# Four layers of graph network and experts: picked rows collected by their readers, transposed hidden from the first matmul, and outputs scattered directly

## The chip, the cores and the metric

The kernel runs on one core of a Trainium2 chip. The metric is the device time of one execution in microseconds, the median of the runs shown. Engines are called by their names: TensorE (PE in the profile, PEld its weight loads), VectorE (DVE), ScalarE (ACT), GpSimd (POOL), SyncE (SP, which here only starts DMAs).

## The reference

A graph of 3125 nodes with 256 features each passes through four layers; a layer is a graph convolution and then an FFN, both added to the node rows. What matters here are the FFNs and the last convolution:

```python
# FFN of layer 1 (here "sw"): one expert of 8 by argmax, capacity-limited, relu, y * prob
# FFN of layer 2 ("mo"): two experts of 8 for each node
xn = layernorm(x) * gamma + beta;  logits = xn @ Wr + br
top_vals, top_idx = top_k(logits, 2);  w = softmax(top_vals)
for e in range(8):
    h = gelu(xn @ W1[e] + b1[e])          # 256 -> 512
    y = y + (h @ W2[e] + b2[e]) * w_full[..., e, None]   # 512 -> 256
x = x + y
# graph convolution of layer 3, twice (256 -> 128, relu, 128 -> 256)
h = layernorm(x) @ W1;  msg = h[s] * (dinv[s] * dinv[d]);  out = segment_sum(msg, d) + b
# FFN of layer 3 ("top"): one expert of 8 for each node
H = gelu(xf @ W1 + b1)                    # 256 -> 1024, shared by the experts
probs = softmax(H @ Wg + bg);  assign = argmax(probs)
out = probs[:, assign] * (H @ Wd[assign] + bd[assign]);  x = x + out
```

## The kernel before

Nodes lie 128 to a tile, 25 tiles and a spare; `g.x` holds all node rows in SBUF. The other big buffers are `g.xn`, `g.acc` ("edge_sums") and `g.acct` ("edge_sums_turned"), each as large as all node rows or twice so, and they serve whatever stage runs. The program is a list of blocks, one after the other, with all engines meeting at a block's end. Inside a block each engine has its own straight list of instructions, and semaphores order them; there is no scheduler.

**Routing and experts.** An FFN with experts first computes logits and sorts: `route` (L1648) gives every node a slot in tiles of 128 that belong to one expert each, and writes the slot lists `r.take` and `r.put`, and the expert of each tile. The experts' block then loops over tiles: GpSimd gathers the tile's rows with an indirect DMA (`take_rows`, L1867), TensorE multiplies with the weights of the tile's expert (a register selects them), GpSimd scatters the finished rows to a table in HBM, `r.back` (`put_rows`, L1871). `collect_rows` (L1874) is a block of its own behind it: SyncE loads the table back in pieces of four tiles (L1887), and VectorE adds each picked row times its weight to the node row (L1911); with two picks there are two tables and 52 such adds. After the last FFN the same block also stores the node rows to the output (L1894, L1895).

**Second layer's experts** (`layer2_ffn`, L2264): 28 pairs of tiles. TensorE's order for a pair is: turn the next pair's rows (L2331, L2332), turn the hidden values of this pair (L2352), first layer of the next pair (L2342, 128x512 results with nodes on partitions), second layer of this pair (L2364). ScalarE lifts the turned rows with gamma and beta (L2389) and takes the Gelu (L2395); VectorE adds the first bias (L2411), copies the turned hidden values out of PSUM (L2418), and adds the second bias (L2428).

**Last convolution** (`Front` at L2984, `count_products` at L3230): the sum over edges is a product with a matrix of edge counts in bf16, which GpSimd places in HBM, one DMA for 128 edges (`place_counts`, L152), beside other work of earlier stages. `COUNTED` says how many are placed where. `Front` computes the statistics of all tiles (L3093, L3096), turns and projects the 25 tiles (L3023, L3033), scales them (L3132) and splits each value into three bf16 parts (L2969 to L2981) in five chunks of five tiles. Then follow the count products (L3273): 25 steps of three parts, seven banks each; SyncE streams in one 836 KB block of counts for each step (L3258). In the profile they are called sum 1; a second such sum follows for the second convolution.

**Last FFN** (`layer3_ffn`, L2447): 16 pairs of tiles; TensorE turns the gathered hidden rows (L2664) and multiplies them with the expert's weights (L2677), VectorE adds the bias (L2722), GpSimd puts the tile.

## Time and profile before

| | |
|---|---|
| median of 3 runs | 4245.36 us (4243.87 to 4262.36) |
| profiled execution | 4245.99 us, its span 4244.3 us |
| TensorE busy | 3174.4 us, 75% of the span |
| VectorE busy | 2021.9 us, 48% |
| GpSimd busy | 2012.1 us, 47% |
| ScalarE busy | 1135.5 us, 27% |
| DMA | 555.13 MB, mean 131 GB/s |
| second FFN's experts and their collecting block | 3264 to 3543 and 3543 to 3579 us |
| front of the last convolution, sum 1 | 3579 to 3618, 3618 to 3723 us |
| last FFN's experts, closing block | 4066 to 4214, 4214 to 4244 us |

Times count from the start of the span. An engine that is idle between two instructions shows what ended the wait in brackets behind the row; "issue" there means that the profile shows nothing that it waited for. Busy shares over the whole span mix stages of different kinds, so the stages in the last three rows are what to look up.

### The profile page before, as it was taken

What the parts mean: (1) busy time and instruction counts of PE and PEld (TensorE: products, weight loads), DVE (VectorE), ACT (ScalarE), POOL (GpSimd) and SP (SyncE); (2) the same over time, 40 slices, a digit from 0 to 9 for tenths busy, and PEclk for the clock granted to TensorE, in tenths of its full rate; (3) what the DMA queues carried; (4) which work ended last, traced back from release to release, by engine and by line L of the source; (5) the groups of instructions that cost most, each with busy time, mean ns of one, the idle gap of its engine ahead of it and who ended that gap; (6) DMA issues with size and microseconds to landing.
All of it is one profiled execution on the core that took longest, in us unless ns stands there. A gap on an engine that the chain in (4) does not pass through costs nothing. (4 is left out here: it accounts for less than half of the span.)

```text
span 4244.3 us, 48160 instructions
## 1 busy us (share of the span) xinstructions
PE 3174.4 (75%) x14638; PEld 2206.0 (52%) x14661; DVE 2021.9 (48%) x4826; ACT 1135.5 (27%) x2521; POOL 2012.1 (47%) x2030
## 2 busy tenths in 40 slices
PE   4787777985888888539976786327975985998966
PEld 3665565773545444329953553113553653545756
DVE  6555556934666666789971333000015335123332
ACT  3444442221222222239951110000012222012310
POOL 5666664664555555575556553771035551200032
PEclk8889988897888888769987898557987997999978
DMA  5444442003777766736632215003404113443444
GB/s 174 156 154 159 158 159 84 17 13 115 205 195 197 200 195 193 249 120 199 197 114 88 93 63 194 23 15 106 151 1 160 55 50 129 162 171 106 147 127 136
DMA packets 288588, 555.13 MB, mean 131 GB/s; under 512 B 62353, under 2 KB 184661, under 8 KB 287702
## 3 DMA queue, kind: packets, MB, share of 16 engines
q1 hardware_dynamic: 207046, 396.42, 28.4%
q0 software_dynamic: 81296, 155.63, 13.3%
q8 instruction: 130, 2.13, 0.2%
q14 instruction: 116, 0.95, 0.1%
HBM read 377.18 MB, written 174.69 MB: 130 GB/s over the span
## 5 line engine op out<-in xcount | busy, mean ns | idle before, releaser
L1296 PE MATMUL bank<-layer_gnn_h_nodes,layer_gnn_s_onehot_t 128*128 x1664 | 558.4, 465 | 96.3 <-DVE layer_gnn_s_onehot_t L1317 54.0
L152 POOL DMA_INDIRECT edge_counts<-repeats,count_cell x416 | 408.1, 981 | 353.8 <-SPq L2891 221.1
L161 POOL DMA_INDIRECT edge_weights<-shares,share_cell x416 | 459.4, 1104 | 242.8 <-PE bank L1574 104.6
L1248 POOL DMA_INDIRECT layer_gnn_s_rows<-gat_rows,src_cols x416 | 403.6, 970 | 346.1 <-DMA kept_rows<-layer_gnn_s_rows 204.8
L534 POOL DMA_INDIRECT layer_gnn_sum_rows<-xn_rows,src_cols x416 | 419.7, 1009 | 207.2 <-issue 103.0
L2860 PE MATMUL bank<-layer_gnn_b_weights,xn_nodes 128*128 128x391 f32 x768 | 301.2, 535 | 209.1 <-issue 176.4
L1296 PEld LDWEIGHTS bank<-layer_gnn_h_nodes,layer_gnn_s_onehot_t 128*128 128x128 f32 x1664 | 323.1, 216 | 196.5 <-issue 121.7
L2860 PEld LDWEIGHTS bank<-layer_gnn_b_weights,xn_nodes 128*128 128x128 f32 x768 | 156.0, 203 | 353.9 <-issue 228.5
L598 PE MATMUL bank<-layer_gnn_sum_onehot,layer_gnn_sum_rows 128*128 128x256 f32 x832 | 303.8, 449 | 11.6 <-issue 10.7
L1306 ACT ACTIVATE layer_gnn_s_enc<-bank 128x256 f32<-128x256 f32 x416 | 154.3, 384 | 587.0 <-PE bank L1289 367.1
L1325 DVE TENSOR_TENSOR layer_gnn_s_mix<-bank,layer_gnn_s_enc 128x256 f32<-128x256 f32 x416 | 175.8, 423 | 251.0 <-PE bank L1296 142.0
L2943 DVE TENSOR_TENSOR x_nodes<-x_nodes,bank 128x256 f32<-128x256 f32 x25 | 10.4, 417 | 551.0 <-PE bank L2921 520.7
L1573 PE MATMUL bank<-layer_gnn_w_onehot,layer_gnn_w_part 128*128 128x256 f32 x832 | 251.0, 384 | 16.2 <-DVE layer_gnn_w_part L1618 14.8
L3273 PE MATMUL bank<-layer_gnn_gcn_sum_counts,layer_gnn_parts 128*128 128x512 bf16 (+1 forms) x1027 | 211.2, 365 | 10.1 <-DVE layer_gnn_parts L2981 7.4
L623 ACT ACTIVATE layer_gnn_sum_onehot<-layer_gnn_sum_dist,ones 128x384 f32<-128x384 f32 x208 | 126.3, 608 | 331.1 <-PE bank L599 173.7
L599 PEld LDWEIGHTS bank<-layer_gnn_sum_onehot,layer_gnn_sum_rows 128*128 128x128 f32 x832 | 181.8, 219 | 48.2 <-issue 16.9
L599 PE MATMUL bank<-layer_gnn_sum_onehot,layer_gnn_sum_rows 128*128 128x128 f32 x832 | 184.1, 304 | 9.4 <-issue 9.3
L2167 PE MATMUL bank<-layer_ffn_e_w,layer_ffn_e_ht 128*128 128x256 f32 x512 | 129.4, 413 | 71.7 <-DVE layer_ffn_e_y L2223 60.2
L1317 DVE TENSOR_TENSOR layer_gnn_s_onehot_t<-layer_gnn_s_dst_across,edge_sums 128x256 f32<-128x256 int32 x416 | 172.9, 416 | 4.5 <-DMA layer_gnn_s_edge_attr<-attr_parts 4.5
L1574 PEld LDWEIGHTS bank<-layer_gnn_w_onehot,layer_gnn_w_part 128*128 128x128 f32 x832 | 159.3, 191 | 21.9
L610 ACT ACTIVATE layer_gnn_sum_dist<-iota_row,ayer_gnn_sum_minus_local 128x128 f32<-128x128 f32 (+1 forms) x416 | 166.0, 446 | 15.7 <-DVE ayer_gnn_sum_minus_local L632 9.8
L1332 DVE TENSOR_REDUCE layer_gnn_alpha<-layer_gnn_s_mix 128x8 f32<-128x256 f32 x416 | 169.7, 408 | 0.0
(645 smaller groups left out, 5936.0 us busy)
## 6 DMA issues: line engine op xcount, KB each, us to landing
kept_rows<-layer_gnn_s_rows SPq DMA_DIRECT2D x104, 512.0 KB
layer_gnn_w_rows<-kept_rows SPq DMA_DIRECT2D x104, 512.0 KB
edge_weights<-layer_gnn_sum_zeros SPq DMA_DIRECT2D x108, 400.0 KB
layer_gnn_b_weights<-edge_weights SPq DMA_DIRECT2D x54, 782.0 KB
layer_gnn_gcn_sum_counts<-edge_counts SPq DMA_DIRECT2D x50, 836.0 KB
layer_gnn_s_dst_across<-in_dst_row SPq DMA_DIRECT2D x104, 256.0 KB
edge_counts<-layer_gnn_no_edges SPq DMA_DIRECT2D x25, 836.0 KB, 8.4
layer_ffn_e_w<-in_l1f_w SPq DMA_DIRECT2D x16, 1024.0 KB
```

The lines of the kernel that those rows point to most:

```text
L152: nc.gpsimd.indirect_dma_start(g.counts, bass.IndirectOffsetOnAxis(ap=g.cell[:, sent(t):sent(t) + 1].bitcast(U32), axis=0), g.repeats[:, s ...
L161: nc.gpsimd.indirect_dma_start(g.weights, bass.IndirectOffsetOnAxis(ap=g.share_cell[:, sent(t):sent(t) + 1].bitcast(U32), axis=0), g.share ...
L534: nc.gpsimd.indirect_dma_start(rows[:, t % U, :], None, table, bass.IndirectOffsetOnAxis(ap=g.srcc[:, t:t + 1].bitcast(U32), axis=0)).then ...
L598: nc.tensor.matmul(sums(p)[:, c, :], rows[:, t % U, c * P:(c + 1) * P], onehot[:, p % 4, P:3 * P], start=True, stop=False)
L599: last = nc.tensor.matmul(sums(p)[:, c, 0:P], rows[:, (t - 1) % U, c * P:(c + 1) * P], onehot[:, p % 4, 0:P], start=False, stop=True)
L1248: nc.gpsimd.indirect_dma_start(rows[:, t % U, :], None, htable, bass.IndirectOffsetOnAxis(ap=g.srcc[:, t:t + 1].bitcast(U32), axis=0)).the ...
L1296: last = nc.tensor.matmul(g.ps[4 + t % 4][:, 0:D + HEADS], onehot_t[:, t % 4, k, :], hflat[:, ds(w * AW + (k * AW + HEADS), D + HEADS)], s ...
L1317: nc.vector.tensor_tensor(onehot_t[:, t % 4, :, :], dst[:, t // Q % PARTS, t % Q * P:(t % Q + 1) * P].unsqueeze(1).to_broadcast([P, 2, P]) ...
L1325: nc.vector.tensor_tensor(mix[:, t % 4, :], g.ps[4 + t % 4][:, 0:D], enc[:, t % 4, :], ALU.mult).then_inc(mixed, 1)
L1573: nc.tensor.matmul(sums(p)[:, c, :], part[:, p % 4, 1, c * P:(c + 1) * P], onehot[:, p % 4, P:3 * P], start=True, stop=False)
L2860: last = nc.tensor.matmul(g.ps[4 * c + j][:, 0:w], rows, weights[:, i % S, j * w:(j + 1) * w], start=(s == 0), stop=(s == WT - 1))
L3273: last = nc.tensor.matmul(g.ps[b][:, 0:cells(b)], parts[:, k, s * P:(s + 1) * P], counts[:, s % S, b * 512:b * 512 + cells(b)], start=(s = ...
```

## The change

It has four parts.

- **A.** In the first layer's FFN the 97 counts that GpSimd places beside the experts are spread over seven of the eight experts instead of all eight.
- **B.** In the second layer's experts the first layer uses the weights as the stationary operand and the turned rows as the moving one, so hidden values come out with the hidden index on partitions and needn't be turned. [...] The first bias becomes one column for each 128 hidden values, added with a broadcast. `turn_hidden` and `copy_hidden` go.
- **C.** The collecting block behind them goes. `Front` loads the picked rows itself in seven chunks (tiles 0, 3, 6, 10, 13, 17, 21 to 25), VectorE adds them tile by tile and takes the statistics, and only tiles 0 to 2 are projected ahead of the count products; the others are turned and multiplied between groups of count products, in bank 7.
- **D.** The last FFN's gate stores the node rows to a table in HBM; GpSimd also gathers each tile's node rows; VectorE adds weight times result to them; GpSimd scatters the sums to the output. For this the routing carries each slot's weight (`weighs=True`). The closing block goes.

```diff
@@ layer1_ffn
-                first_of = lambda e: COUNTED[0] * e // E
+                first_of = lambda e: COUNTED[0] * min(e, E - 1) // (E - 1)
@@ layer2_ffn, TensorE
                 def first_layer(i):
-                    nc.tensor.reg_load(own, r.expert[0:1, ds(2 * i, 2)])
                     for s in range(2):
                         t = 2 * i + s
-                        e = nc.tensor.snap(own[s], min_val=0, max_val=E - 1)
-                        pe.wait_ge(xt_ready, t + 3)
-                        pe.wait_ge(biased, t + 1)
-                        for c in range(2):
-                            last = nc.tensor.matmul(g.ps[2 + s][:, :], xt[:, s, c * P:(c + 1) * P], w1[:, c, ds(e * H2, H2)],
-                                                    start=(c == 0), stop=(c == 1))
+                        pe.wait_ge(xt_ready, t + 1)
+                        pe.wait_ge(w1_staged, t + 1)
+                        if t >= 2:
+                            pe.wait_ge(biased, t - 1)
+                        for f in range(NC):
+                            for c in range(2):
+                                last = nc.tensor.matmul(g.ps[2 + s][:, f * P:(f + 1) * P], staged[:, s, c, f * P:(f + 1) * P], xt[:, s, c * P:(c + 1) * P],
+                                                        start=(c == 0), stop=(c == 1))
                         last.then_inc(hidden, 1)
...
                 for i in range(0, PAIRS - 1):
-                    turn_rows(i + 1)
-                    turn_hidden(i)
                     first_layer(i + 1)
+                    if i + 2 < PAIRS:
+                        turn_rows(i + 2)
                     second_layer(i)
@@ layer2_ffn, ScalarE: lift_rows(i + 1), then for pair i
-                        act.wait_ge(biased, t + 3)
-                        nc.scalar.activation(h[:, s, :], h[:, s, :], ACT.Gelu).then_inc(active, 1)
+                        act.wait_ge(biased, t + 1)
+                        if t >= 2:
+                            act.wait_ge(product, t + 1)
+                        nc.scalar.activation(ht[:, s, :], h[:, s, :], ACT.Gelu).then_inc(active, 1)
@@ layer2_ffn, VectorE
+                def stage_w1(i):
+                    nc.vector.reg_load(own, r.expert[0:1, ds(2 * i, 2)])
+                    for s in range(2):
+                        t = 2 * i + s
+                        e = nc.vector.snap(own[s], min_val=0, max_val=E - 1)
+                        if t >= 2:
+                            dve.wait_ge(hidden, t - 1)
+                        nc.vector.tensor_copy(staged[:, s, :, :], w1[:, :, ds(e * H2, H2)]).then_inc(w1_staged, 1)
...
                 for i in range(1, PAIRS):
                     add_bias(i)
+                    if i + 1 < PAIRS:
+                        stage_w1(i + 1)
                     finish(i - 1)
-                    copy_hidden(i)
-        collect_rows(nc, g, "mo", r, 2, [g.acc, g.acct[:, :, :].rearrange("p c n -> p (c n)").rearrange("p (t d) -> p t d", d=D)])
@@ Front
+        self.cuts = (0, 3, 6, 10, 13, 17, 21, ST)
+        self.turn_at = {2 * (t - self.cuts[1]): t for t in range(self.cuts[1], ST)}
+    def between(self, pe, s, k):
+        q = 3 * s + k
+        if q - 1 in self.turn_at:
+            self.multiply(pe, self.turn_at[q - 1])
+        if q in self.turn_at:
+            self.turn(pe, self.turn_at[q])
...
+        for c, (lo, hi) in enumerate(self.chunks):          # ScalarE
             act.wait_ge(self.aggr, hi)
             nc.scalar.activation(g.rstd[:, lo:hi], g.mv[:, lo:hi, 1], ACT.Sqrt, bias=g.eps[:, 0:1]).then_inc(self.root, 1)
+            for t in range(lo, hi):
+                act.wait_ge(self.turned, t + 1)
...
+        for c, (lo, hi) in enumerate(self.chunks):          # VectorE
+            nxt = list(range(hi, self.cuts[c + 2])) if hi < ST else []
+            invert(c)
+            for t in range(lo, hi):
+                evict(t)
+                if c and nxt:
+                    prepare(nxt.pop(0))
+            rest(c)
+            low(c)
+            for t in nxt:
+                prepare(t)
@@ layer3_ffn
-        r = new_route(nc, g, stack, "top", 1, T3 * P)
+        r = new_route(nc, g, stack, "top", 1, T3 * P, weighs=True)
...
+                    sp.dma_start(table.rearrange("(t p) d -> p t d", p=P), g.x[:, :, :]).then_inc(nodes_stored, 16)
...
+                        dve.wait_ge(nodes_in[t % IN], 16 * (t // IN + 1))
+                        nc.vector.scalar_tensor_tensor(out=y[:, t % OUT, :], in0=y[:, t % OUT, :], scalar=r.slot_weight[:, t:t + 1],
+                                                       in1=nodes[:, t % IN, :], op0=ALU.mult, op1=ALU.add).then_inc(copied, 1)
...
-                    put_rows(nc, r, y[:, t % OUT, :], t).then_inc(stored[t % OUT], 16)
+                    nc.gpsimd.indirect_dma_start(g.out, bass.IndirectOffsetOnAxis(ap=r.put[:, t:t + 1].bitcast(U32), axis=0), y[:, t % OUT, :], None,
+                                                 bounds_check=NODES - 1, oob_is_err=False).then_inc(stored[t % OUT], 16)
+                    if t + IN < T3:
+                        take_nodes(t + IN)
-        collect_rows(nc, g, "top", r, 1, [g.xn], g.out)
```

`prepare(t)` is the two adds of the picked rows, the statistics and their aggregate, each waiting for the one before.

TensorE's order in the second layer's experts, one pair, before: `bank` is a PSUM bank, `edge_sums_turned` the rows, the turned rows and the hidden values, `layer_ffn_w` the expert weights.

```order
L2331 MATMUL bank<-identity,edge_sums_turned 128x128
L2332 MATMUL bank<-identity,edge_sums_turned 128x128
L2331 MATMUL bank<-identity,edge_sums_turned 128x128
L2332 MATMUL bank<-identity,edge_sums_turned 128x128
L2352 MATMUL bank<-identity,edge_sums_turned 128x128 x8
L2335 TENSOR_LOAD layer_ffn_mo_expert
L2342 ISA
L2342 MATMUL bank<-layer_ffn_w,edge_sums_turned 128x512
```

And now (lines are one to fifteen further down; `xn_nodes` holds the staged weights):

```order
L2344 MATMUL bank<-edge_sums_turned,xn_nodes 128x128 x16
L2332 MATMUL bank<-identity,edge_sums_turned 128x128
L2333 MATMUL bank<-identity,edge_sums_turned 128x128
L2332 MATMUL bank<-identity,edge_sums_turned 128x128
L2333 MATMUL bank<-identity,edge_sums_turned 128x128
L2349 TENSOR_LOAD layer_ffn_mo_expert
L2357 ISA
L2357 MATMUL bank<-layer_ffn_w,edge_sums_turned 128x256
```

The eight turns of hidden values are gone, the four products of 512 columns are sixteen of 128, and the first layer stands ahead of the turns of the pair after it.

VectorE's order for one pair of the same block, before:

```order
L2405 TENSOR_LOAD layer_ffn_mo_expert
L2411 ISA
L2411 TENSOR_TENSOR edge_sums_turned<-bank,xn_nodes 128x512
L2411 ISA
L2411 TENSOR_TENSOR edge_sums_turned<-bank,xn_nodes 128x512
L2421 TENSOR_LOAD layer_ffn_mo_expert
L2428 ISA
L2428 TENSOR_TENSOR edge_sums_turned<-bank,xn_nodes 128x256
L2428 ISA
L2428 TENSOR_TENSOR edge_sums_turned<-bank,xn_nodes 128x256
L2418 COPY edge_sums_turned<-bank 128x512 x2
```

And now:

```order
L2412 TENSOR_LOAD layer_ffn_mo_expert
L2419 ISA
L2419 TENSOR_TENSOR edge_sums_turned<-bank,layer_ffn_b_cols 128x512
L2419 ISA
L2419 TENSOR_TENSOR edge_sums_turned<-bank,layer_ffn_b_cols 128x512
L2403 TENSOR_LOAD layer_ffn_mo_expert
L2409 ISA
L2409 COPY xn_nodes<-layer_ffn_w 128x1024
L2409 ISA
L2409 COPY xn_nodes<-layer_ffn_w 128x1024
L2423 TENSOR_LOAD layer_ffn_mo_expert
L2430 ISA
```

The copies out of PSUM behind the second bias are gone; the staging copies stand between the two bias adds.

TensorE's order at the start of sum 1, before; the first rows of 25 tiles, all of which stand ahead of the counts:

```order
L3023 MATMUL bank<-identity,x_nodes 128x128 x4
L3039 MATMUL bank<-layer_gnn_w,ones 128x128 x2
L3033 MATMUL bank<-layer_gnn_w,edge_sums 128x128 x2
L3023 MATMUL bank<-identity,x_nodes 128x128 x2
L3033 MATMUL bank<-layer_gnn_w,edge_sums 128x128 x2
```

And now:

```order
L3069 MATMUL bank<-layer_gnn_w,ones 128x128 x2
L3050 MATMUL bank<-identity,x_nodes 128x128 x6
L3062 MATMUL bank<-layer_gnn_w,edge_sums 128x128 x6
L3313 MATMUL bank<-layer_gnn_gcn_sum_counts,layer_gnn_parts 128x512 x6
L3313 MATMUL bank<-layer_gnn_gcn_sum_counts,layer_gnn_parts 128x261
L3050 MATMUL bank<-identity,x_nodes 128x128 x2
L3313 MATMUL bank<-layer_gnn_gcn_sum_counts,layer_gnn_parts 128x512 x6
L3313 MATMUL bank<-layer_gnn_gcn_sum_counts,layer_gnn_parts 128x261
L3062 MATMUL bank<-layer_gnn_w,edge_sums 128x128 x2
```

Three tiles stand ahead of the first group of counts; the other turns (L3050) and projections (L3062) stand between groups.

## Rows read from the trace of the kernel before

**Rows 1.** Table of windows: us, busy PE, PEld, DVE, ACT, POOL, PEclk, DMA, GB/s.

```profile
3264.40:3543.40 279.00, 250.46 (x1008) 167.34 (x1008) 98.08 (x168) 78.80 (x169) 148.23 (x152) 0.95 0.17 53
3543.40:3579.50 36.10, 0.00 (x0) 0.01 (x1) 21.30 (x52) 0.01 (x1) 0.03 (x1) 0.54 0.62 192
3579.50:3618.10 38.60, 24.78 (x155) 22.10 (x157) 25.54 (x93) 15.89 (x38) 5.43 (x5) 0.81 0.33 124
3618.10:3723.50 105.40, 104.87 (x514) 51.17 (x523) 11.51 (x6) 1.58 (x3) 23.38 (x23) 1.00 0.49 163
...
4065.80:4213.80 148.00, 141.61 (x768) 126.40 (x768) 35.71 (x64) 19.12 (x32) 62.34 (x64) 0.97 0.45 142
4213.80:4244.30 30.50, 0.00 (x0) 0.00 (x0) 10.46 (x26) 0.00 (x0) 0.00 (x0) 0.53 0.66 221
```

**Rows 2.** Timeline, TensorE, experts of FFN 2: start, us, line, operation, idle before.

```profile
3281.80 1.04 PE L2352 MATMUL bank<-identity,edge_sums_turned 128*128 128x128 f32 x8
...
3282.73 3.70 PE L2342 MATMUL bank<-layer_ffn_w,edge_sums_turned 128*128 x8
...
3291.09 3.69 PE L2342 MATMUL bank<-layer_ffn_w,edge_sums_turned 128*128 x8
...
3309.91 5.39 PE L2342 MATMUL bank<-layer_ffn_w,edge_sums_turned 128*128 x8 [2.01 <-issue]
```

**Rows 3.** Groups by line, same stage: count, busy us, mean ns, idle before.

```profile
L2342 PE MATMUL bank<-layer_ffn_w,edge_sums_turned 128*128 x224 | 115.5, 663 | 22.0 <-issue 20.4 <-ACT edge_sums_turned L2389 1.6
...
L2411 DVE TENSOR_TENSOR edge_sums_turned<-bank,xn_nodes 128x512 f32<-128x512 f32 x56 | 37.9, 689 | 55.9 <-PE bank L2342 36.4 <-issue 17.1 <-DMA layer_gnn_s_edge_attr<-attr_parts 2.2
```

**Rows 4.** Timeline of VectorE and GpSimd: an issue under L1815, an issue alone.

```profile
3247.30 3.63 DVE L1815 TENSOR_TENSOR edge_sums_turned<-iota_row,yer_ffn_mo_route_place_f 128x3328 bf16<-128x3328 f32 x1
...
3248.32 3.45 POOL L152 DMA_INDIRECT edge_counts<-repeats,count_cell  x1 [0.31 <-issue]
...
3380.70 0.98 POOL L1867 DMA_INDIRECT edge_sums_turned<-xn_rows,layer_ffn_mo_take  x1 [0.30 <-issue]
```

**Rows 5.** Instructions of lines 1183 and 1904: duration ns min, median, max.

```profile
L1183 DVE CAST layer_gnn_f_split<-layer_gnn_f_rest x2: 799/800/800, 996.7 to 1001.5; 128x1248 bf16<-128x1248 f32 x2
...
L1904 DVE TENSOR_TENSOR x_nodes<-x_nodes,edge_sums x7: 683/1225/1226, 2579.4 to 2587.9; 128x1024 f32<-128x1024 f32 x6, 128x512 f32<-128x512 f32 x1
```

**Rows 6.** Timeline, all engines, from the collecting block to sum 1.

```profile
3550.65 0.38 SPq L1887 DMA_DIRECT2D edge_sums<-layer_ffn_mo_back  x1
...
3556.63 1.67 DVE L1911 SCALAR_TENSOR_TENSOR x_nodes<-edge_sums,layer_ffn_mo_weight,x_nodes 128x256 f32<-128x256 f32 x4 [14.45 <-DMA edge_sums_turned<-layer_ffn_mo_back]
...
3579.52 1.73 DVE L3093 BATCH_NORM_STATS2 ln_stats<-x_nodes 128x6 f32<-128x256 f32 x5 [1.34 <-PEq L3375]
...
3584.42 1.22 PE L3039 MATMUL bank<-layer_gnn_w,ones 128*128 128x128 f32 x4 [3.81 <-DMA layer_gnn_b<-in_l3g_b]
...
3614.60 0.81 DVE L2981 TENSOR_TENSOR layer_gnn_parts<-edge_sums,layer_gnn_parts 128x640 bf16<-128x640 f32 x1
...
3618.09 105.45 PE L3273 MATMUL bank<-layer_gnn_gcn_sum_counts,layer_gnn_parts 128*128 128x512 bf16 x514 [1.53 <-DVE edge_sums_turned L3132]
```

**Rows 7.** Timeline, end of two routings: with weights (2217), without (4056).

```profile
2217.43 1.02 DVE L1812 TENSOR_TENSOR er_ffn_sw_route_hot_tile<-iota_row,ayer_ffn_sw_route_tile_f 128x832 bf16<-128x832 f32 x1
...
2234.24 0.98 POOL L1867 DMA_INDIRECT layer_ffn_e_rows<-xn_rows,layer_ffn_sw_take  x1 [2.79 <-POOLq L1657]
...
4056.02 1.02 DVE L1812 TENSOR_TENSOR r_ffn_top_route_hot_tile<-iota_row,yer_ffn_top_route_tile_f 128x832 bf16<-128x832 f32 x1
...
4065.82 0.99 POOL L1867 DMA_INDIRECT edge_sums_turned<-hidden_rows,layer_ffn_top_take  x1 [24.67 <-SPq L2640]
```

**Rows 8.** Timeline, GpSimd: the last put.

```profile
4212.79 0.97 POOL L1871 DMA_INDIRECT layer_ffn_top_back<-edge_sums,layer_ffn_top_put  x1 [2.48 <-DVE edge_sums L2722]
```

**Rows 9.** Instructions of line 2640 at the end of its block: duration ns, start.

```profile
L2640 POOLq DRAIN  x1: 5287/5287/5287, 4215.5 to 4215.5; - x1
```

**Rows 10.** Timeline, TensorE, last expert of FFN 1.

```profile
2555.98 5.63 PE L2167 MATMUL bank<-layer_ffn_e_w,layer_ffn_e_ht 128*128 128x256 f32 x16 [4.97 <-DVE layer_ffn_e_y L2223]
```

262 lines of the change are left out of this document (129 added, 133 removed).

## The prediction

> **What bounds the kernel now.** I read the page first: TensorE is busy 75% of the span, GpSimd and VectorE just under half, and the chain that ended last is only the closing block's load and adds. An average like that prices nothing, so the next view was the table of windows over the stages that the change touches [rows 1]. The reader is to see three kinds of stretch there. In the experts of the second layer's FFN (3264 to 3543) and of the last one (4066 to 4214) TensorE is busy 90% and 96% of the time. In the 36 us after the second layer's experts it is not busy at all: loads and VectorE's adds stand alone. From 3580 to 3618 it works on the projection, and only after that do the 525 count products run back to back for 105.4 us (75 groups of seven). The last 30.5 us hold again no TensorE work. So there are two serial collecting blocks, one serial projection, and two TensorE-bound stages.
>
> The timeline of the second FFN's experts then gives the beat: the first-layer group of line 2342 starts at 3282.73 and again at 3291.09, so a smooth pair of tiles takes 8.36 us [rows 2]. Twenty-eight pairs at that beat make 234 us, and the stage takes 279. The other 44 us are a ramp and hesitations: one group of line 2342 starts 2.01 us late and runs 5.39 us instead of 3.70 [rows 2], and over the stage such starts sum to 22.0 us of TensorE's idle time, nearly all put down to "issue" [rows 3]. The trace doesn't say what they are. I carry them over unchanged, and that is my weakest point.
>
> **Second layer's experts (B).** Eight transposes of hidden and their two copies go. Their pitch is (1.04-0.27)/7 = 0.11 us, and the eight hold TensorE 0.93 us, from 3281.80 to 3282.73 [rows 2]. The first layer's 8 recorded passes of 512 columns become 32 of 128 columns: 3.53 us before (3282.73 to the next group), 32 x 0.11 = 3.52 after. TensorE's pair is then 8.36-0.93 = 7.4 us. GpSimd becomes the floor: an issue takes 0.98+0.30 = 1.28 us [rows 4], and while counts are placed a pair has six (two takes, two puts, two counts), 7.7 us, in 21 of the 28 pairs. Gain: 21 x 0.66 + 7 x 0.93 = 20 us.
>
> New is the staging copy of 128x1024 f32 from SBUF to SBUF, twice a pair, with a register load. No row shows it. An f32 copy that reads one SBUF operand takes 0.80 us for 1248 columns, a two-operand add 1.23 us for 1024 [rows 5]: so 0.66 to 1.23 each. It stands where a copy from PSUM of half the size stood, and behind it wait `finish` and the weights of the next pair. Between `hidden` of pair i and first layer i+1 TensorE has four row transposes and the second layer, 8.36-0.93-3.53 = 3.9 us. VectorE needs two bias adds of 0.69 [rows 3] and two copies in it, 2.7 us (with 1.23 it is 3.9, no slack). I take 0.66, the copy's own row. The risk is GpSimd: an issue that met the 3.63 us operation of line 1815 took 3.45 us, not 0.98, and ended 0.84 us after it [rows 4]. An issue met by a staging copy would lose at most the copy's length, 2 x 0.66 a pair, if every copy met one; GpSimd's pair would be 7.7 to 9.0. I take nothing for it in the smooth pairs, since the 44 us of hesitations give GpSimd time to catch up, and keep 21 x 1.3 = +27 for the range. Bounds of B: -45 (half of the hesitations go too) to +7; taken **-20**.
>
> The Trainium skill ("SBUF — State Buffer", section "SBUF: two separate sides") says that an fp32 copy from SBUF to SBUF on VectorE holds the port pair that it shares with GpSimd for its whole length, and that GpSimd can't write a transfer's descriptors meanwhile. The row of the long operation agrees with a block until its end. By its figure of about 3100 ns for an overlapped transfer against 620 alone, each copy would cost GpSimd some 2.5 us rather than at most 0.66.
>
> **No collecting block; the front collects (C).** Before, from the last put (3543.4) to the last count product of sum 1 (3723.5) lie 180.1 us [rows 1]. After: the block's end and the first load at 3550.65 stay, and so does the landing, VectorE starting at 3556.63 [rows 6]; the four weight loads are behind the first chunk, and landed 4.9 us after their issue before (3579.5 to 3584.4 [rows 6]), so they are in time. Three tiles are collected before anything else: each 2 x 0.42 (1.67 for four), 0.35 of statistics (1.73 for five) [rows 6], 0.1 of aggregate and three hand-overs of 0.1: 1.6, together 4.8 us, 3561.4. Then centred weights, root, inverse, lift, three products, three evictions and the chunk's four split operations, which for 640 columns took 0.81 us [rows 6] and here have 384: some 6.5 us (4 to 10), so that counting starts near 3568 instead of 3618. The 22 other tiles are turned and multiplied between count groups: 6 passes of 0.11, 22 x 0.66 = +14.5 on TensorE. A group of counts is 105.4/75 = 1.41 us. ScalarE waits for the statistics of a whole chunk before the first lift, while TensorE is to multiply the chunk's first tile two groups (2.8 us) in: 4.8+1.1-2.8 = 3.1 us of stall in chunk 1, as much in chunk 2, whose last tile is collected behind the splitting, about 1.1 in two later ones: 8.5. For a lower clock in and after stalls I add 7 (the window before counting had a granted clock of 0.81, the counting 1.00 [rows 1]). End: 3568+105.4+14.5+8.5+7 = 3703.4, **-20**. Without stalls -35; with twice as many and counting delayed to 3572, -1. Transfers: 25 x 0.84 MB of counts and 6.6 MB of rows in 153 us are 180 GB/s; the window of the collecting block moved 192 [rows 1]. Close, but hidden but for the start.
>
> **The last FFN (D).** The closing block goes. The last put ends at 4213.76 [rows 8]; the extra multiply-add after the bias adds 0.42 and a hand-over: 4214.3. GpSimd's drain starts 1.7 us after the put's end and takes 5.29 [rows 9], and about 1 us closes the program: 4222.5 against 4244.3, -21.8. GpSimd gets six issues a pair, 7.7 us; the pair takes 148.0/16 = 9.2 with its ramp, 8.6 smooth, so TensorE hides them, with 0.9 to spare. The routing now carries weights. From line 1812 to the first take it is 16.8 us where weights are carried and 9.8 where not [rows 7]: +7.0. The node rows' store replaces two small clears, among transfers that have the gate's whole time; nothing. Sum **-15** (-18 to -8: cover lost if an issue takes 0.2 more).
>
> **First layer's counts (A).** The last expert loses its 13 counts, in which TensorE once waited 4.97 us [rows 10]; the other seven get two more each, 2.5 us, mostly beside products. Taken **-1**, from -8 to +8.
>
> **Sum.** -20-20-15-1 = -56 on the profiled execution's 4246.0: 4190. The median of the runs shown is 0.6 lower; the prediction is 4190 too.
>
> **Rivals.**
> 1. *The hesitations grow with TensorE's instructions.* They are put down to issue, and a pair has 52 passes instead of 36: 44 x 16/36 = +20, B is zero. The same if GpSimd is the floor at 8.4 us. For: idle by issue. Against: the last FFN's experts have 48 a pair and none of it (clock 0.97, busy 96%). Time 4210.
> 2. *The front's overlap gives nothing.* Each of the seven chunks stalls as the first (7 x 3), and the clock falls with each. For: ScalarE's wait for a whole chunk; against: from chunk 3 on the tiles are collected ahead. Time 4208.
> 3. *Slower: each staging copy blocks GpSimd as line 1815 did*, 3.45-0.98 = 2.47 us a copy [rows 4]. GpSimd's pair is 7.7+4.9 = 12.6 with counts and 5.1+4.9 = 10.0 without, the stage 21 x 12.6 + 7 x 10.0 = 335 against 279: B is +56, the time 4246+56-36 = 4266. It decides from a block of 2.1 us a copy, where it eats the 36 that the other parts bring. Against: the copy is a fifth as long.
> 4. *Hesitations vanish,* since turned rows and hidden now have more slack (a whole second layer between `turned` and its use). Another -35: 4155.
>
> **Chances.** Forecast 0.57, rival 1 0.17, rival 2 0.13, rival 3 0.05, rival 4 0.08. The forecast's own range is 4175 to 4205; to leave out no more than 2 in 10 it becomes 4162 to 4216. What a measurement of this kernel can tell from no change is about 0.5%, 21 us: faster is below 4224, which all of the first two rivals, rival 4 and nearly all of the forecast are: 0.91; within 0.5% 0.06; slower 0.03, the upper half of rival 3.
>
> **What the profile after would show.** B: first-layer groups 7.4 to 7.7 us apart, staging copies of 0.66; if GpSimd is never idle at its puts, it is the floor. If issues of 2 us and more stand beside the copies, rival 3. C: the first count product 24.6 us after the last put's end, idle of TensorE in two or three places of 3 us within 135 us of counting; rival 2 if all seven have it. D: the first take 16.8 us after line 1812, and the end 9.2 us after the last put's start. The forecast is wrong if one of these three terms is off by more than 15 us, the hesitations above all.

## The result and the profile after

The median of 35 runs of the changed kernel is 4229.95 us (4205.5 to 4256.43), that of 35 runs of the kernel before 4251.01 us (4237.38 to 4270.18). The ratio is 0.9949 with a 95% interval of 0.9936 to 0.9963: 21 us faster, where 56 were forecast, and outside the range of 4162 to 4216 us. The profiled execution took 4215.66 us, its span 4213.9.

The table of windows over the stages of [rows 1], in the changed kernel (start:end, length, busy us of TensorE, its weight loads, VectorE, ScalarE and GpSimd with their instructions, TensorE's granted clock, DMA share, GB/s):

```profile
3260.00:3533.80 273.80, 240.54 (x1456) 210.01 (x1456) 94.31 (x166) 76.99 (x169) 151.94 (x153) 0.91 0.17 54
3533.80:3557.50 23.70, 4.96 (x23) 4.53 (x25) 8.20 (x24) 3.76 (x8) 0.00 (x0) 0.63 0.63 217
3557.50:3689.70 132.20, 124.07 (x643) 67.03 (x655) 58.58 (x138) 16.34 (x40) 27.45 (x26) 0.98 0.52 178
4038.20:4203.60 165.40, 148.02 (x768) 129.17 (x768) 49.30 (x96) 18.89 (x32) 94.28 (x96) 0.95 0.47 147
4203.60:4213.90 10.30, 0.00 (x0) 0.00 (x0) 0.00 (x0) 0.00 (x0) 0.00 (x0) 0.60 0.00 0
```

The collecting block and the serial projection, 74.7 us together before, have become the second row, 23.7 us. The fourth row is what to look at: the last FFN's experts hold the same 768 TensorE instructions, but last 165.4 us instead of 148.0, with 94.28 us of GpSimd's issues beside them instead of 62.34.

Cut at events that both kernels have (first gather, last put, first count product and so on), the spans differ by stage like this. The starts of these cuts are the first and last instructions of the gather, put and count lines.

| stage, us | before | after | difference | forecast |
|---|---|---|---|---|
| start to first gather of the first FFN (unchanged code) | 2234.2 | 2225.4 | -8.8 | 0 |
| first FFN's experts to their last put (A) | 332.0 | 337.4 | +5.4 | -1 |
| to the first gather of the second FFN | 695.4 | 695.2 | -0.2 | 0 |
| second FFN's experts to their last put (B) | 280.8 | 274.9 | -5.9 | -20 |
| last put to first count product (C) | 75.6 | 24.7 | -50.9 | -50 |
| sum 1 (C) | 105.4 | 132.2 | +26.8 | +30 |
| to the first gather of the last FFN (routing, D) | 342.3 | 348.6 | +6.3 | +7 |
| last FFN's experts to their last put (D) | 147.0 | 164.4 | +17.4 | +1 |
| last put to the end (D) | 31.5 | 11.3 | -20.2 | -22 |

Without the first row, where nothing was changed, the two profiles differ by 21 us, as the medians do. Over fourteen profiles of this study that row lies anywhere from 2203.5 to 2269.8 us. The stages behind it repeat better, where the code is the same: the first FFN's experts within 10 us (334.7 to 344.6), the second's within 9 (268.8 to 277.5), the last's within 5 (159.6 to 164.4). So every experiment below is read first in its own stage, and a difference of less than that says little. Part B alone gained 3 to 12 us by this, and the last FFN's experts lost 13 to 17.

In the last FFN's experts of the changed kernel, GpSimd (timeline: start, us, engine, line, operation, [idle before]) and, below it, TensorE and VectorE of the same microseconds:

```profile
4119.34 0.94 POOL L1868 DMA_INDIRECT edge_sums_turned<-hidden_rows,layer_ffn_top_take  x1 [0.30 <-issue]
4120.59 1.02 POOL L2731 DMA_INDIRECT out<-edge_sums,layer_ffn_top_put  x1 [0.30 <-issue]
4121.91 0.97 POOL L1868 DMA_INDIRECT xn_nodes<-xn_rows,layer_ffn_top_take  x1 [0.31 <-issue]
4123.19 0.94 POOL L1868 DMA_INDIRECT edge_sums_turned<-hidden_rows,layer_ffn_top_take  x1 [0.30 <-issue]
4127.96 1.02 POOL L2731 DMA_INDIRECT out<-edge_sums,layer_ffn_top_put  x1 [3.83 <-DVE edge_sums L2721]
```

```profile
4115.21 1.91 PE L2660 MATMUL bank<-identity,edge_sums_turned 128*128 128x128 f32 x16
4116.96 7.07 PE L2673 MATMUL bank<-layer_ffn_wd,layer_ffn_e_ht_odd 128*128 x32
4124.55 0.27 PE L2660 MATMUL bank<-identity,edge_sums_turned 128*128 128x128 f32 x1 [0.52 <-issue]
4125.95 1.84 PE L2660 MATMUL bank<-identity,edge_sums_turned 128*128 128x128 f32 x15 [1.13 <-issue]
...
4122.52 0.69 DVE L2705 COPY edge_sums<-bank 128x512 f32<-128x512 f32 x1 [5.46 <-DMA layer_gnn_gcn_sum_counts<-edge_counts]
...
4126.19 0.42 DVE L2718 TENSOR_TENSOR edge_sums<-bank,edge_sums 128x256 f32<-128x256 f32 x1 [2.97 <-DMA edge_sums<-layer_ffn_sw_back]
```

GpSimd issues one indirect DMA after the other, 12 in a row with 0.3 us between them (the longest gap is 0.31), from 4108.79 to 4124.1. TensorE has turned the next pair's rows by 4117.12, but VectorE copies the second tile of them (L2705) only at 4122.52, 5.4 us later. This copy waits for nothing but TensorE's turns and a product that was done by 4115.4. Its bias add (L2718) is late in the same way: it needs the product of the pair's first tile (half way through the 32 instructions, about 4120.5), VectorE is free at 4123.21, and it starts at 4126.19, 2 us after GpSimd has fallen silent. The tiles that these lines blame belong to DMAs of far earlier stages, so the names say nothing. The add also waits until the put of four tiles earlier has left its buffer; that put was issued at 4108.79. Then GpSimd waits 3.83 us for VectorE. Before the change GpSimd issued two at a time here and none of this happened. And it is not every signal beside such a row of issues that is late: earlier in the same row, at 4115.52, a bias add started 0.15 us after its product's end.

The drain of GpSimd at the end of this block, which [rows 9] shows with 5.29 us:

```profile
L2635 POOLq DRAIN  x1: 7902/7902/7902, 4205.0 to 4205.0; - x1
```

It takes 2.6 us more, and so the end comes 11.3 us after the last put's start, not 9.2.

### The profile page after: what moved, and what is told of

It reads as the page before. It is cut to its first block and busy times, and to the rows that moved or that the text cites. A ratio compares the mean times of both kernels' runs of the same rounds, so it can differ in the third digit from the quotient of the medians.

```text
span 4213.9 us, 49028 instructions
## 1 busy us (share of the span) xinstructions
PE 3165.6 (75%) x15083; PEld 2251.0 (53%) x15109; DVE 2034.1 (48%) x4851; ACT 1136.2 (27%) x2529; POOL 2042.5 (48%) x2061
## 5 line engine op out<-in xcount | busy, mean ns | idle before, releaser
L1297 PE MATMUL bank<-layer_gnn_h_nodes,layer_gnn_s_onehot_t 128*128 x1664 | 545.2, 456 | 99.8 <-DVE layer_gnn_s_onehot_t L1318 57.0
L2867 PE MATMUL bank<-layer_gnn_b_weights,xn_nodes 128*128 128x391 f32 x768 | 301.9, 535 | 207.0 <-issue 175.7
L599 PE MATMUL bank<-layer_gnn_sum_onehot,layer_gnn_sum_rows 128*128 128x256 f32 x832 | 312.3, 456 | 18.9 <-issue 18.1
L1326 DVE TENSOR_TENSOR layer_gnn_s_mix<-bank,layer_gnn_s_enc 128x256 f32<-128x256 f32 x416 | 175.7, 422 | 243.1 <-PE bank L1297 105.3
L3313 PE MATMUL bank<-layer_gnn_gcn_sum_counts,layer_gnn_parts 128*128 128x512 bf16 (+1 forms) x1024 | 220.5, 369 | 11.9 <-DVE layer_gnn_parts L2988 10.7
L600 PEld LDWEIGHTS bank<-layer_gnn_sum_onehot,layer_gnn_sum_rows 128*128 128x128 f32 x832 | 184.2, 222 | 45.5 <-issue 13.5
L599 PEld LDWEIGHTS bank<-layer_gnn_sum_onehot,layer_gnn_sum_rows 128*128 128x128 f32 x832 | 152.6, 222 | 44.0 <-issue 41.2
L1575 PEld LDWEIGHTS bank<-layer_gnn_w_onehot,layer_gnn_w_part 128*128 128x128 f32 x832 | 159.2, 191 | 21.8
```

Source lines behind the costliest of these rows:

```text
L599: nc.tensor.matmul(sums(p)[:, c, :], rows[:, t % U, c * P:(c + 1) * P], onehot[:, p % 4, P:3 * P], start=True, stop=False)
L600: last = nc.tensor.matmul(sums(p)[:, c, 0:P], rows[:, (t - 1) % U, c * P:(c + 1) * P], onehot[:, p % 4, 0:P], start=False, stop=True)
L1297: last = nc.tensor.matmul(g.ps[4 + t % 4][:, 0:D + HEADS], onehot_t[:, t % 4, k, :], hflat[:, ds(w * AW + (k * AW + HEADS), D + HEADS)], s ...
L1326: nc.vector.tensor_tensor(mix[:, t % 4, :], g.ps[4 + t % 4][:, 0:D], enc[:, t % 4, :], ALU.mult).then_inc(mixed, 1)
L2867: last = nc.tensor.matmul(g.ps[4 * c + j][:, 0:w], rows, weights[:, i % S, j * w:(j + 1) * w], start=(s == 0), stop=(s == WT - 1))
L3313: last = nc.tensor.matmul(g.ps[b][:, 0:cells(b)], parts[:, k, s * P:(s + 1) * P], counts[:, s % S, b * 512:b * 512 + cells(b)], start=(s = ...
```

## The experiments

Each was timed beside the kernel before on the same chip, and the ratio is to that. For orientation, the changed kernel itself is 0.9949; l2_memsets, which leaves its stage as long as it was, came out at 0.9915, so a ratio by itself says little about 0.3%. Two theories stood against each other. **Burst:** while GpSimd issues indirect DMAs back to back, the other engines' work and signals are held up. **Own stream:** the hesitations come with TensorE's own instructions (rival 1 of the prediction). A third, **traffic**, blamed the bytes that the new gathers move.

| kernel | ratio to before | 95% interval | stage that it edits, us: changed kernel / this |
|---|---|---|---|
| no_node_takes | 0.9899 | 0.9864 to 0.9934 | last FFN, first gather to end: 175.7 / 161.3 |
| one_gather | 0.9904 | 0.9869 to 0.9940 | the same: 175.7 / 157.5 |
| pause_top | 0.9898 | 0.9863 to 0.9932 | the same: 175.7 / 167.7 |
| mo_counts_early | 0.9965 | 0.9945 to 0.9984 | second FFN's experts: 274.9 / 221.3; stage that took the counts, to the first gather: 695.2 / 742.1 |
| before_counts_early | 1.0063 | 1.0045 to 1.0082 | kernel before, the same: 280.8 / 243.9 and 695.4 / 748.4 |
| l2_paced | 0.9516 | 0.9490 to 0.9541 | first FFN's last put to second FFN's first gather: 695.2 / 521.9 |
| l2_pause | 0.9611 | 0.9575 to 0.9648 | the same: 695.2 / 547.2 |
| l2_memsets | 0.9915 | 0.9885 to 0.9945 | the same: 695.2 / 695.0 |
| l2_pause4 | 0.9919 | 0.9889 to 0.9948 | the same: 695.2 / 686.4 |
| combo1 | 0.9479 | 0.9438 to 0.9520 | several, below |
| combo3 | 0.9473 | 0.9436 to 0.9511 | several, below |
| combo2 | 0.9337 | 0.9305 to 0.9370 | several, below |

### The last FFN's experts: fewer issues, one gather, a gap

**no_node_takes** leaves out the 26 later node-row gathers, so most output rows lack their own node row:

```diff
-                    if t + IN < T3:
-                        take_nodes(t + IN)
...
-                        dve.wait_ge(nodes_in[t % IN], 16 * (t // IN + 1))
+                        dve.wait_ge(nodes_in[t % IN], 16)
```

> The changed kernel with only the first six node-row gathers of the last FFN's experts: the other 26 are left out, and VectorE adds whatever lies in the six buffers (so most output rows miss their own node row). GpSimd then has 4 issues a pair of tiles there, not 6. Theory (burst): other engines' signals are held back while GpSimd issues indirect DMAs back to back, and that is what the last FFN's experts pay. Then first take to end of the program falls from 175.7 us in the profile of the changed kernel to 156 to 160, and the pair is 8.65 us throughout. Rival (TensorE's own instruction stream): TensorE's instructions are unchanged, so 175.7 stays within 3 us. Rival (traffic): 3.4 MB less moves, some 5 us.

Measured: 161.3 us from the first gather to the end, a little above the 156 to 160 of the burst theory; six profiles in which this stage is the changed kernel's have 170.8 to 175.7. TensorE's stream was not touched, so "own stream" falls for this stage; traffic and burst are left.

**one_gather** keeps the bytes and halves the added issues: hidden row and node row lie side by side in one table.

```diff
-    hidden_rows = nc.dram_tensor("hidden_rows", (NODES, H3), F32).ap()
+    hidden_rows = nc.dram_tensor("hidden_rows", (NODES, H3 + D), F32).ap()
...
                     if t + IN < T3:
-                        take_nodes(t + IN)
+                        take_rows(nc, r, hidden_rows, slots[t % IN], t + IN).then_inc(loaded[t % IN], 16)
```

> The changed kernel with hidden rows and node rows in one table of 1280 columns, gathered by one indirect DMA a tile: 4 issues a pair in the last FFN's experts, the same bytes, complete computation. Burst theory: 156 to 162 us from first take to end instead of 175.7, total 12 to 18 us below the changed kernel. Rival (traffic): bytes are the same, so 175.7 stays. Rival (TensorE's own stream): 175.7 stays. Both rivals: total within 5 us of the changed kernel.

The table of windows of that stage (columns as above):

```profile
4067.30:4217.10 149.80, 141.63 (x768) 126.36 (x768) 49.97 (x96) 19.12 (x32) 63.49 (x64) 0.97 0.50 162
```

The 64 issues of the kernel before, its 141.6 us of TensorE, and nearly its length (148.0), with VectorE's 32 multiply-adds and all bytes of the change in it (162 GB/s). First gather to end is 157.5. So the 17 us were the issues, not the bytes. One thing more differs: the gather now stands behind the tile's put, and no longer waits for TensorE's turns by itself.

**pause_top** goes the other way, with more work for GpSimd:

```diff
+                def pause():
+                    nc.gpsimd.memset(g.xn[:, NT - 1, :], 0.0).then_inc(paused, 1)
+                    n_paused[0] += 1
+                    pool.wait_ge(paused, n_paused[0])
...
+                    pause()
                     if t + IN < T3:
                         take_nodes(t + IN)
+                        pause()
```

> The changed kernel with a small memset on GpSimd, waited for, after every put and every node gather of the last FFN's experts (58 of them, some 0.3 us each): bursts are broken up, GpSimd's work grows by 17 us. Burst theory, if a gap of a few tenths of a us lets the held signals out: first take to end falls below 170 us. If signals need GpSimd idle for longer, or GpSimd's occupancy itself is what costs: 180 us or more.

```profile
4062.50:4219.90 157.40, 144.06 (x768) 126.06 (x768) 49.82 (x96) 18.90 (x32) 113.14 (x154) 0.97 0.50 155
```

GpSimd is busy 113 us instead of 94, and the experts take 157.4 us instead of 165.4: a gap of about 0.6 us behind two issues of three takes away 8 us of the 17, and 3 to 8 beside the six profiles. What matters is not how busy GpSimd is.

### The second FFN's experts without the 42 counts

```diff
-COUNTED = (97, 302, 336, 348, 374)
+COUNTED = (97, 344, 378, 390, 416)
```

in the changed kernel (**mo_counts_early**) and in the kernel before (**before_counts_early**).

> The changed kernel with the 42 counts of the second FFN's experts placed earlier, in the weighted products of the second layer, by the numbers 344, 378, 390, 416 in the table of counts: complete computation. Burst theory: first take to last put of the second FFN's experts falls from 274.9 us to 215 to 235, as 4 issues a pair leave gaps. Rival (hesitations come with TensorE's 52 passes a pair): the stage stays at 265 to 275. The weighted products may grow by up to 42 x 1.28 = 54 us if GpSimd's issues there lie on the path, by nothing if they fall into its long idle time before the sums; I expect under 15.

> The kernel before with the 42 counts of the second FFN's experts placed in the second layer's weighted products, complete computation. With the changed kernel that stage fell from 274.9 to 221.3 us. If part B's smooth saving is real (8.36 to 7.5 us a pair): here first take to last put is 240 to 248 us, some 24 more than 221.3. If B saves nothing even then: 221 to 226.

TensorE's groups of line 2342 in before_counts_early (count, busy us, mean ns, idle before):

```profile
L2342 PE MATMUL bank<-layer_ffn_w,edge_sums_turned 128*128 x224 | 105.9, 617 | 0.5 <-ACT edge_sums_turned L2389 0.3 <-issue 0.2
```

It is the line of [rows 3] with 22.0 us of idle time; 0.5 are left. The same for the changed kernel: its experts take 221.3 us, and its first and second layer wait for nothing but the start,

```profile
L2344 PE MATMUL bank<-edge_sums_turned,xn_nodes 128*128 128x128 f32 x896 | 107.6, 279 | 3.0 <-DVE xn_nodes L2409 2.1 <-ACT edge_sums_turned L2382 0.4
L2357 PE MATMUL bank<-layer_ffn_w,edge_sums_turned 128*128 x448 | 101.2, 379 | 0.0
```

Without the counts part B is worth 243.9-221.3 = 22.6 us, near the 24 expected. With them the hesitations cost 280.8-243.9 = 36.9 us before and 274.9-221.3 = 53.6 after: 17 of the 23 go back to them (11 to 19 with the stage's 268.8 to 277.5 us in nine profiles). These sizes stand to each other as TensorE's passes in a pair, 36 and 52 (36.9 x 52/36 = 53.3), which is rival 1's rule; but GpSimd's six issues of 7.7 us also fill the new pair of 7.5 us and left 0.7 us free in the old one. No run tells these two apart. The traces lean to the second: before, GpSimd's issues there stand in 16 rows of six and one of twelve, if every gap of 0.4 us or more ends a row; after, in nine rows of six and six of twelve. The rows of twelve begin at 3335, 3365, 3396, 3426, 3456 and 3486 us, and a hesitation of TensorE sets in 9 to 11 us into each of them (one more, at 3312, stands in a row of twelve with one gap of 0.56 us). These are from the first:

```profile
3348.13 0.81 PE L2357 MATMUL bank<-layer_ffn_w,edge_sums_turned 128*128 x3 [1.03 <-issue]
3349.55 6.44 PE L2357 MATMUL bank<-layer_ffn_w,edge_sums_turned 128*128 x13 [0.62 <-issue]
```

My guess that the moved counts would fall into idle time (under 15 us) was wrong: they cost 47 to 53 us in their new place, over a microsecond each. That led to the next group.

### The second layer's weighted products

There GpSimd places 205 counts in a row, in both kernels. GpSimd and TensorE at 2755 us in the changed kernel:

```profile
2756.05 0.96 POOL L153 DMA_INDIRECT edge_counts<-repeats,count_cell  x1 [0.30 <-issue]
2757.32 0.96 POOL L153 DMA_INDIRECT edge_counts<-repeats,count_cell  x1 [0.31 <-issue]
...
2755.95 0.81 PE L2867 MATMUL bank<-layer_gnn_b_weights,xn_nodes 128*128 128x391 f32 x1 [1.99 <-issue]
2758.75 0.81 PE L2867 MATMUL bank<-layer_gnn_b_weights,xn_nodes 128*128 128x391 f32 x1 [1.99 <-issue]
```

TensorE starts one product every 2.80 us, as if by a clock, and "waits" 1.99 us each time for nothing that the profile shows; neither does the program make it wait between the products of one step. The windows with and without the counts:

```profile
2700.00:2800.00 100.00, 29.14 (x36) 10.36 (x36) 0.00 (x0) 0.00 (x0) 75.76 (x80) 0.50 0.07 16
...
2900.00:3000.00 100.00, 96.79 (x280) 54.44 (x280) 0.00 (x0) 3.97 (x8) 0.00 (x0) 0.94 0.48 153
```

36 products in 100 us beside 80 issues, 280 once GpSimd is silent. The granted clock is 0.50 in the first window, the lower of TensorE's two levels (1.2 and 2.4 GHz), and 0.94 in the second, near the higher. From 2640 to 2660 us, when the products began to stand apart, it was still 1.00, and from 2660 to 2680 0.57, so its fall follows the hold-up; a product by itself takes 0.81 us at the lower level and 0.49 at the higher.

Two further rivals are out by this trace. Waiting for instructions is not what sets the products apart: from 2656.7 to 2895 TensorE starts 88 of them, and its block is reached by a single transfer of an instruction queue. Nor does a queue of unfinished count DMAs pile up: GpSimd waits before each count until the fourth one before it has landed, and in the held-up windows it is never idle for more than 0.4 us. But the hold-up does not begin with the issues. The counts start at 2619.11, and TensorE keeps its full pace for 38 us more:

```profile
2590.04 66.64 PE L2867 MATMUL bank<-layer_gnn_b_weights,xn_nodes 128*128 128x391 f32 x195 [31.38 <-DMA layer_gnn_b_weights<-edge_weights]
```

Four kernels edit that loop.

```diff
@@ l2_paced
-            place_counts(nc, g, pool, COUNTED[0], COUNTED[1])
+            steps = len(order) - 2
+            for t in range(COUNTED[0], COUNTED[1]):
+                pool.wait_ge(used, 1 + (t - COUNTED[0]) * steps // (COUNTED[1] - COUNTED[0]))
+                place_counts(nc, g, pool, t, t + 1)
@@ l2_pause: behind each count (l2_pause4: behind each fourth)
+                nc.gpsimd.memset(scratch[:, 0:256], 0.0).then_inc(paused, 1)
+                pool.wait_ge(paused, n + 1)
@@ l2_memsets: behind all counts
+            for n in range(100):
+                nc.gpsimd.memset(scratch[:, :], 0.0).then_inc(paused, 1)
+                pool.wait_ge(paused, n + 1)
```

> The changed kernel with the 205 counts of the second layer's weighted products paced by TensorE's steps there (GpSimd waits for step k before count 4k), complete computation. In the profile of the changed kernel TensorE starts one product of that stage every 2.8 us while GpSimd issues back to back for 253 us, and one every 0.33 us after. Burst theory (GpSimd's back-to-back indirect DMAs hold up the other engines): last put of the first FFN to first take of the second FFN's routing falls from 695 us by 100 to 200, the total by as much. Rival (the count DMAs themselves, their number, slow the stage by their traffic): the same number of DMAs, so no gain, within 10 us of the changed kernel.

> The changed kernel with a memset of 128x256 on GpSimd, waited for, after each of the 205 counts of the weighted products: the pitch of a count grows from 1.26 to about 1.6 us, the stretch of counts from 259 to 328 us. If a gap suffices: TensorE runs near 0.33 us a product in it and the stage is bound by the 328 us, at least 80 us shorter than before. If GpSimd's being busy is what holds TensorE: the stage grows by up to 70 us.

> The changed kernel with 100 extra memsets of 128x512 on GpSimd, one after the other, behind the 205 counts of the weighted products, where TensorE runs at 0.33 us a product; complete computation. Burst theory: it is the issuing of indirect DMAs that holds others up, not GpSimd's work, so TensorE keeps 300 products in 100 us beside the memsets and the total stays within 5 us of the changed kernel. Rival (a busy GpSimd of any kind holds others up): 50 to 60 us more.

> The changed kernel with a waited memset on GpSimd after every fourth of the 205 counts in the second layer's weighted products (complete computation): GpSimd's stretch of counts is 277 us instead of 259. If one gap of some 0.6 us in four issues lets TensorE run, the stage becomes as short as with paced counts (last put of the first FFN to first take of the second FFN 500 to 530 us instead of 695). If every issue needs a gap behind it, the stage stays above 600 us.

l2_pause:

```profile
2650.00:2750.00 100.00, 100.00 (x305) 57.64 (x304) 0.00 (x0) 3.97 (x8) 82.28 (x128) 1.00 0.50 152
```

l2_pause4:

```profile
2700.00:2800.00 100.00, 32.45 (x40) 11.19 (x39) 0.00 (x0) 0.00 (x0) 74.17 (x90) 0.50 0.09 24
```

l2_memsets, where the memsets stand:

```profile
2900.00:2950.00 50.00, 46.24 (x132) 26.25 (x133) 0.00 (x0) 0.00 (x0) 42.41 (x81) 0.91 0.48 161
```

GpSimd at 85% with memsets alone leaves TensorE its pace (132 products in 50 us). Some 64 counts in 100 us, each with a memset and a gap of 0.6 us behind it, leave TensorE at 305 products in 100 us, its full pace, at a GpSimd busier than in the burst (82 to 76). One such gap in four issues changes next to nothing: 40 products instead of 36, the stage 686.4 instead of 695.2 (691.2 to 698.3 in four profiles of kernels that don't edit it). So it is the issuing of indirect DMAs in unbroken rows, not GpSimd's work, and it is worth 148 us in this one stage. Pacing by TensorE's own steps does better still, 173 us. That the paced kernel has all 205 DMAs rules out their number and bytes.

The paced kernel also shows that "each issue needs a gap behind it" would be too simple. Its issues come in groups of four, as in l2_pause4, and from 2715 to 2737 us the gaps between the groups are as short as there, 0.58 to 0.76 us. Yet TensorE runs at full pace beside them:

```profile
2721.02 15.96 PE L2870 MATMUL bank<-layer_gnn_b_weights,layer_gnn_b_extra 128*128 128x391 f32 x48
2730.16 0.96 POOL L153 DMA_INDIRECT edge_counts<-repeats,count_cell  x1 [0.30 <-issue]
2731.70 0.95 POOL L153 DMA_INDIRECT edge_counts<-repeats,count_cell  x1 [0.58 <-issue]
2732.95 0.95 POOL L153 DMA_INDIRECT edge_counts<-repeats,count_cell  x1 [0.30 <-issue]
```

The same row of issues, one in 1.36 us here and in 1.34 us in l2_pause4, goes with both paces. What differs is what went before. In the paced kernel TensorE is held up too, from 2635 to 2656 us, and gets free when GpSimd, waiting for TensorE's step, falls silent for 2.6 and then 3.0 us. So a hold-up sets in some time into an unbroken row and lasts until GpSimd pauses for long enough; a gap of 0.6 us in four issues didn't end it, two pauses of 3 us did, and a gap behind each issue kept it from starting.

### Several stages at once

**combo1** is the changed kernel with part A undone, one_gather and l2_paced. **combo2** adds: in the first FFN's experts three counts stand ahead of each put instead of twelve ahead of the first; the 34 counts of the second layer's sums are paced by the products; in the second FFN's experts a waited memset stands behind each count. **combo3** is combo1 with a short memset behind every third placed count or weight everywhere.

```diff
@@ combo2, first FFN's experts
-                    place_counts(nc, g, pool, first_of(e), first_of(e + 1))
+                    lo, hi = first_of(e), first_of(e + 1)
                     for n in range(NR):
+                        place_counts(nc, g, pool, lo + (hi - lo) * n // NR, lo + (hi - lo) * (n + 1) // NR)
                         pool.wait_ge(guarded, NR * e + n + 1)
```

> The changed kernel with three edits in three stages, complete computation: part A undone (97 counts over eight experts), the counts of the weighted products paced by TensorE's steps, hidden and node rows of the last FFN in one gather. Each is read in its own stage. A undone: if A cost something, first take to last put of the first FFN's experts falls from about 339 us (mean of eight profiles with A) to the 330 of the two kernels without it; if A saved 1 as predicted it stays at 339 or above. Last FFN's experts to the end: 157 us. Total: 180 to 195 us below the changed kernel's 0.995 of the kernel before, so 0.947 of it.

> As the kernel with three edits, and in three more stages GpSimd's bursts are broken up (complete computation): in the first FFN's experts three counts stand before each of the four puts of an expert instead of twelve before the first; in the second layer's sums the 34 counts are paced by the products; in the second FFN's experts a waited memset stands behind each of the 42 counts. Burst theory: first FFN's experts 300 to 320 us, second FFN's experts 235 to 250 instead of 270 to 275 (GpSimd then has 8.3 us of work in a pair), sums some us shorter: 40 to 70 us in all. Rival (GpSimd's total work is what bounds these stages): no gain, the second FFN's experts 14 us longer.

> As the kernel with three edits, with a short waited memset (128x64) on GpSimd behind every third placed count and every third placed edge weight, in all stages (complete computation). If short gaps cure the hold-up wherever it occurs: the second FFN's experts fall below 260 us, the first layer's stages that place weights get shorter too, and the total is 20 to 60 us below the kernel with three edits. If 0.1 us more in three issues is too short a gap: within 10 us of it.

| stage, us | changed | combo1 | combo2 | combo3 |
|---|---|---|---|---|
| first FFN's experts | 337.4 | 335.3 | 298.5 | 329.5 |
| to the second FFN's first gather | 695.2 | 520.1 | 494.5 | 521.3 |
| second FFN's experts | 274.9 | 274.1 | 271.5 | 271.7 |
| last FFN, first gather to end | 175.7 | 157.4 | 159.1 | 159.6 |

Part A: with it nine profiles have 334.7 to 344.6 us, mean 339.8; the four without it (the kernel before, before_counts_early, combo1, combo3) 328.0 to 335.3, mean 331.2. It costs some 8.6 us, though the ranges touch. Smaller groups give 33 us in the same stage, paced counts in the sums 26 us. The memset behind each count of the second FFN's experts gave 2.6 us, no more than profiles differ, where 25 to 40 were expected. A likely reason, not tested: behind a count stand a put and a gather with 0.3 us between them, so only one issue in three has the gap. The short gaps of combo3 do nothing that stands out in any of these stages, as l2_pause4 would have it. combo2, at 0.9337 of the kernel before (median 3970.1 us beside 4250.1), beats both kernels, by some 280 and 260 us.

## Why the prediction was wrong

**C came out as summed, though not in each of its steps.** The first count product comes 23.7 us after the last put's end, against 24.6 in the forecast; sum 1 is longer by 26.8 us, against 30. The stalls, where TensorE waits for ScalarE, which waits for a whole chunk, are there (TensorE's projection, sum 1 of the changed kernel):

```profile
3575.83 0.71 PE L3062 MATMUL bank<-layer_gnn_w,edge_sums 128*128 128x128 f32 x4 [2.79 <-ACT edge_sums L3098]
...
3603.48 0.71 PE L3062 MATMUL bank<-layer_gnn_w,edge_sums 128*128 128x128 f32 x4 [2.80 <-ACT edge_sums L3098]
```

2.79 us at the first tile of chunk 2, against 3.1 in the forecast, and 2.80 at the first of chunk 4, where I had 1.1; chunk 1, where I had 3.1 again, stalls only 0.4, and chunks 5 and 6 0.7 each. All such waits sum to 7.4 us, against 8.5: two of the sizes were wrong and offset each other, which is luck. Of the 7 us that I had added for the clock some 5 are left in the sum (132.2-105.4-14.5-7.4); the granted clock was 0.98 over the whole stage, and no row says what these 5 are. Rival 2 is out. The sum of C is -24.1 against -20.

**B failed in the term that I carried over unchanged.** The smooth saving is there: first-layer groups come 7.46 us apart,

```profile
3363.30 3.73 PE L2344 MATMUL bank<-edge_sums_turned,xn_nodes 128*128 128x128 f32 x32
...
3370.76 3.73 PE L2344 MATMUL bank<-edge_sums_turned,xn_nodes 128*128 128x128 f32 x32
```

and 22.6 us fall away where no counts are placed. But the 44 us of hesitations were not a constant: they grew by 17 us. I took a stall with the releaser "issue" on TensorE as one that has no partner, although in the same table GpSimd issued without a break. Rival 1, which had its size, I gave 0.17 because the last FFN's experts had 48 passes a pair and no hesitation; they also had only four issues a pair, and with six, after the change, they had the hesitations too.

**D failed in one step: with six issues a pair, 7.7 us, "TensorE hides them, with 0.9 to spare".** The closing block brought 20.2 of the 21.8 us, the routing cost 6.3 of 7.0. The 32 added gathers, priced at nothing because GpSimd had room, cost 17.4 us (13 to 17 over the profiles): with three issues behind every tile GpSimd's pauses between pairs of issues closed up, and bursts of 12 held up the signals of the others.

**A** was to gain 1 and cost 5.4 to 8.6. The counts that the last expert lost are two more in each of seven bursts; that these are what costs, no run shows by itself.

Rival 3, the slower side, is out by its size. With staging copies all through the stage, GpSimd's issues there keep their length but for a few:

```profile
L1868 POOL DMA_INDIRECT edge_sums_turned<-xn_rows,layer_ffn_mo_take x56: 945/988/1114, 3257.9 to 3510.2; - x56
L1872 POOL DMA_INDIRECT layer_ffn_mo_back<-edge_sums_turned,layer_ffn_mo_put x56: 966/972/1474, 3278.0 to 3532.8; - x56
```

Medians of 988 and 972 ns beside copies, 984 and 972 in the kernel before. The longest put began inside a pair of copies:

```profile
3338.84 1.29 DVE L2409 COPY xn_nodes<-layer_ffn_w 128x1024 f32 x2
3338.92 1.46 POOL L1872 DMA_INDIRECT layer_ffn_mo_back<-edge_sums_turned,layer_ffn_mo_put  x1 [0.30 <-issue]
```

It ended 0.25 us after the copies. Three more puts that began inside such a pair do the same: 1.47 us at 3399.54, 3429.62 and 3489.34, each ending 0.23 to 0.25 us after the copies. The Trainium skill ("SBUF — State Buffer", section "SBUF: two separate sides") has such a copy shut GpSimd out for its length. These four puts agree with it, at 0.5 us each and 2 us for the stage. An issue that was under way when the copies began lost 0.3 us at most, and none comes near the 2.5 us that the prediction worked out. The same section says that TensorE and ScalarE never wait on anyone else's SBUF port. TensorE is held up here while GpSimd issues, by 148 to 173 us in one stage; whether a port is what holds it, no run shows.

**What stays open.** The runs show that the hold-up needs GpSimd's unbroken rows of indirect DMAs and that breaking or pacing these ends it. They don't show its path in the chip, nor why it sets in only after some time, 38 us in one stage and 8 to 11 us in two others. They also don't separate whether it grew in part B with TensorE's passes or with the length of the bursts.

## What to carry to other kernels

Before an indirect DMA is added to GpSimd "because it has room", look at the gaps between its issues, not at its busy share: one more issue a tile can close the gaps between them, and then the other engines' signals come late. A row of single instructions at a fixed distance with "issue" as releaser is a hold-up with a partner; look for the engine that is issuing without a pause in the same window. Pace long rows of such DMAs by a signal of the engine that they run beside, or put a short waited operation behind each of them, and put two gathers of the same rows into one.

## What the runs showed of the hardware

- Beside back-to-back indirect DMAs of GpSimd (0.96 us and 0.30 us between them) TensorE started an f32 product of 391 columns every 2.80 us, at a granted clock of 0.50; beside a silent GpSimd or beside separated issues every 0.33 us, beside memsets every 0.38. This began 38 us after the first of the issues. DMA traffic was 16 GB/s in the held-up window and 153 behind it, since the loads wait for TensorE's steps.
- A gap of 0.6 us behind each issue lifted this wholly, one behind each fourth issue hardly (40 products for 36 in 100 us). Pauses of 2.6 and 3.0 us ended it, and full pace went on beside groups of four with 0.58 to 0.76 us between them.
- In a row of 12 issues the signal of finished turns reached VectorE 5.4 us late, and a bias add whose product was done at 4120.5 started at 4126.19, 2 us after the row's end.
- A put issued inside a pair of staging copies of VectorE took 1.46 to 1.47 us instead of 0.97, and ended 0.23 to 0.25 us after the copies (four cases).
- An SBUF-to-SBUF copy of 128x1024 f32 on VectorE, which the trace before could only bound, took 0.69 us in the median of 56 (0.68 to 0.84).
